# Weight addresses of a routed tile computed in one place, and the expert activation split into float16 halves before it is transposed

## What was changed

Four things change in the loop over tiles:

- The float32 activation `act32` (128 tokens x 192) is split into float16 halves before the transposes: ScalarE copies it to float16, VectorE subtracts in two pieces (64 and 128 columns). TensorE then makes three float16 transposes of 128 columns, where it made two float32 ones, and ScalarE takes all three out of PSUM in one copy of 384 columns. The two ScalarE copies (128 and 64 partitions) and the two VectorE subtractions from PSUM are gone.
- `experts_of` stands behind the gate and up matmuls of its tile instead of ahead of them.
- `pe.lower_ap` computes the addresses of a routed tile's weights ahead of the matmuls that use them: those of the down weights ahead of `turn_in`, those of the gate and up weights at the end of the tile before.
- On VectorE the picking of token numbers and shares (`share_pick`) is taken out of `turn_out` and stands behind the gate product. `gate` has one buffer instead of two.

The declarations of three new semaphores are left out of the diff.

```diff
--- before.py
+++ after.py
@@ -123,6 +123,7 @@
         counts, tiles, tile_end = carve(E), carve(E), carve(E)
         ended = [carve(E) for _ in range(2)]
         pad_row = carve(ROW // 2)
+        half_word = carve(I)
         matched, share, token = carve(DEEP * K), carve(DEEP), carve(DEEP).bitcast(i32)
 
         STAGED = PREP * (3 * H + HC * (I + IC))
@@ -131,11 +132,10 @@
         xg_words = [carve(ROW // 2) for _ in range(XG)]
         xg = [words.bitcast(f16) for words in xg_words]
         xT = [carve(H).bitcast(f16).rearrange("p (s c t) -> p s c t", s=2, c=HC) for _ in range(2)]
-        gate = [carve(I) for _ in range(2)]
+        gate = carve(I)
         act32 = [carve(I) for _ in range(2)]
-        aT_hi = [carve(P // 2).bitcast(f16) for _ in range(2)]
-        aT_lo = [carve(P // 2).bitcast(f16) for _ in range(2)]
-        aT_tail = [carve(P // 2).bitcast(f16) for _ in range(2)]
+        halves = [words.bitcast(f16) for words in (half_word, carve(I))]
+        aT = [carve(3 * P // 2).bitcast(f16).rearrange("p (n t) -> p n t", n=3) for _ in range(2)]
 
         sums = [[W[:, 2 * H * TS * (ACCS * b + n):2 * H * TS * (ACCS * b + n + 1)].bitcast(f32).rearrange("p (j h) -> p j h", j=TS)
                  for n in range(ACCS)] for b in range(NB)]
@@ -195,7 +195,7 @@
         psD = ps("psD", [P, 2, S])
         psX = [psT[0][:, 0:H].bitcast(f16), psT[1][:, 0:H].bitcast(f16)]
         psG = [psK, psQ]
-        psA = [psV, psT[2]]
+        psA = [bank[:, 0:3 * P // 2].bitcast(f16) for bank in (psV, psT[2])]
         psY = [psD[:, 0, 0:H], psD[:, 1, 0:H]]
 
 
@@ -668,12 +669,16 @@
                     share_out(NB - 1)
                 if a_tile(t):
                     act.wait_ge(gu_ready, t + 1)
-                    nc.scalar.activation(gate[t % 2], psG[t % 2][:, 0:I], ACT.Silu, scale=1 / WS).then_inc(silu_done, 1)
+                    if t >= 1:
+                        act.wait_ge(a_done, t)
+                    nc.scalar.activation(gate, psG[t % 2][:, 0:I], ACT.Silu, scale=1 / WS).then_inc(silu_done, 1)
                 if a_tile(t - 1):
                     u = (t - 1) % 2
                     act.wait_ge(a_turned, t)
-                    nc.scalar.activation(aT_hi[u], psA[u][:, 0:P], ACT.Copy).then_inc(aT_hi_done, 1)
-                    nc.scalar.activation(aT_tail[u][0:IC], psA[u][0:IC, P:2 * P], ACT.Copy).then_inc(aT_hi_done, 1)
+                    nc.scalar.activation(aT[u].rearrange("p n t -> p (n t)"), psA[u], ACT.Copy).then_inc(aT_done, 1)
+                if a_tile(t):
+                    act.wait_ge(a_done, t + 1)
+                    nc.scalar.activation(halves[t % 2][:, 0:I], act32[t % 2], ACT.Copy).then_inc(a_hi_done, 1)
                 if a_tile(t - 2):
                     if t == 2:
                         act.wait_ge(xrow_stored, 16 * NB)
@@ -984,6 +989,7 @@
             def turn_out(t):
                 dve.wait_ge(x_turned, t + 1)
                 nc.vector.tensor_copy(xT[t % 2].rearrange("p s c t -> p (s c t)"), psX[t % 2]).then_inc(xT_done, 1)
+            def share_pick(t):
                 if routed_tile(t):
                     if t - NT >= DEEP:
                         dve.wait_ge(y_done, t - DEEP + 1)
@@ -1006,12 +1012,14 @@
                     turn_out(t + 1)
                 if a_tile(t):
                     dve.wait_ge(silu_done, t + 1)
-                    nc.vector.scalar_tensor_tensor(act32[t % 2], psG[t % 2][:, I:GU], 1 / WS, gate[t % 2], ALU.mult, ALU.mult).then_inc(a_done, 1)
-                if a_tile(t - 1):
-                    u = (t - 1) % 2
-                    dve.wait_ge(aT_hi_done, 2 * t)
-                    nc.vector.tensor_tensor(aT_lo[u], psA[u][:, 0:P], aT_hi[u], ALU.subtract)
-                    nc.vector.tensor_tensor(aT_tail[u][IC:P], psA[u][0:IC, P:2 * P], aT_tail[u][0:IC], ALU.subtract).then_inc(aT_lo_done, 1)
+                    nc.vector.scalar_tensor_tensor(act32[t % 2], psG[t % 2][:, I:GU], 1 / WS, gate, ALU.mult, ALU.mult).then_inc(a_done, 1)
+                if a_tile(t + 1):
+                    share_pick(t + 1)
+                if a_tile(t):
+                    dve.wait_ge(a_hi_done, t + 1)
+                    both = halves[t % 2]
+                    nc.vector.tensor_tensor(both[:, I:2 * P], act32[t % 2][:, P:I], both[:, P:I], ALU.subtract).then_inc(a_split, 1)
+                    nc.vector.tensor_tensor(both[:, 2 * P:3 * P], act32[t % 2][:, 0:P], both[:, 0:P], ALU.subtract).then_inc(a_split, 1)
                 if t == 0:
                     place(NB - 1)
                 if t == 1:
@@ -1131,8 +1139,6 @@
                     turn_in(0)
                 if t == NT:
                     pe.wait_ge(late_lo, LATE_N)
-                if t + 4 >= NT and (t + 4 - NT) % BATCH == 0 and t + 4 < TILES:
-                    experts_of((t + 4 - NT) // BATCH)
                 if a_tile(t):
                     pe.wait_ge(xT_done, t + 1)
                     n = 0
@@ -1142,6 +1148,11 @@
                                                     start=(n == 0), stop=(n == 3 * HC - 1))
                             n += 1
                     last.then_inc(gu_ready, 1)
+                if t + 4 >= NT and (t + 4 - NT) % BATCH == 0 and t + 4 < TILES:
+                    experts_of((t + 4 - NT) // BATCH)
+                if routed_tile(t):
+                    for q in range(4):
+                        pe.lower_ap(weights(t, GUW + q * H, H))
                 if a_tile(t + 1):
                     turn_in(t + 1)
                 if t == 0:
@@ -1151,9 +1162,10 @@
                     pe.wait_ge(picks_ranked, NB)
                 if a_tile(t - 1):
                     u = (t - 1) % 2
-                    pe.wait_ge(a_done, t)
-                    nc.tensor.transpose(psA[u][:, 0:P], act32[u][:, 0:P], ident32[:, :])
-                    nc.tensor.transpose(psA[u][0:IC, P:2 * P], act32[u][:, P:I], ident32[:, :]).then_inc(a_turned, 1)
+                    pe.wait_ge(a_split, 2 * t)
+                    for n in range(3):
+                        last = nc.tensor.transpose(psA[u][:, n * P:(n + 1) * P], halves[u][:, n * P:(n + 1) * P], ident16[:, :])
+                    last.then_inc(a_turned, 1)
                 if t == 2:
                     pe.wait_ge(pads_ready, 2)
                 if t == 8:
@@ -1162,11 +1174,14 @@
                     pe.wait_ge(tables_done, 2)
                 if a_tile(t - 2):
                     u = t % 2
-                    pe.wait_ge(aT_lo_done, t - 1)
-                    parts = ((aT_hi[u], 0, P), (aT_tail[u], 1, P), (aT_lo[u], 0, P), (aT_hi[u], 2, P), (aT_tail[u], 3, P))
+                    pe.wait_ge(aT_done, t - 1)
+                    parts = ((0, 0, P), (1, 1, P), (2, 0, P), (0, 2, P), (1, 3, IC))
                     for n, (part, q, height) in enumerate(parts):
-                        last = nc.tensor.matmul(psY[u], part[0:height], weights(t - 2, GUW + q * H, H, height), start=(n == 0), stop=(n == len(parts) - 1))
+                        last = nc.tensor.matmul(psY[u], aT[u][0:height, part], weights(t - 2, GUW + q * H, H, height), start=(n == 0), stop=(n == len(parts) - 1))
                     last.then_inc(y_ready, 1)
+                if routed_tile(t + 1):
+                    for part in range(2 * HC):
+                        pe.lower_ap(weights(t + 1, part * GU, GU))
 
             def project(dst, st, c, which, acted, ready):
                 n = HC * st.b + c
```

More of the change, by code:

```diff
@@ L262, in moe_block @@
         gu_ready, silu_done, a_done = sem("gu_ready"), sem("silu_done"), sem("a_done")
-        a_turned, aT_hi_done, aT_lo_done = sem("a_turned"), sem("aT_hi_done"), sem("aT_lo_done")
+        a_hi_done, a_split = sem("a_hi_done"), sem("a_split")
+        a_turned, aT_done = sem("a_turned"), sem("aT_done")
         y_ready, y_done = sem("y_ready"), sem("y_done")
```

## The computation

```python
logits = xf @ router_w.T + router_b
top_vals, top_idx = jax.lax.top_k(logits, 4)
rw = softmax(top_vals) * 1.8
combine = einsum('tke,tk->te', one_hot(top_idx, E), rw)
g = silu(einsum('th,eih->tei', xf, gate_w))
u = einsum('th,eih->tei', xf, up_w)
routed = einsum('tei,ehi,te->th', g * u, down_w, combine)
shared = (silu(xf @ shared_gate_w.T) * (xf @ shared_up_w.T)) @ shared_down_w.T
out = x + routed + shared
```

## The kernel as it stood

| | |
|---|---|
| time, median of 3 runs | 776.65 us (776.46 to 776.68) |
| profiled execution, its own time | 774.66 us |
| profiled execution, span | 772.7 us |
| mean granted clock of TensorE | 0.916 |
| PE, TensorE matmuls | 613.1 us busy (79%) |
| PEld, its weight loads | 437.6 us (57%) |
| DVE, VectorE | 538.5 us (70%) |
| ACT, ScalarE | 359.8 us (47%) |
| POOL, GpSimd | 465.3 us (60%) |
| the chain that ended last | PE 55%, DVE 20%, DMA 7% of the span |
| PE busy from 480 to 560 us | 78.22 of 80 us at a granted clock of 1.00 |

### Its profile

One profiled execution on the slowest core, in us unless ns is written; L12 is line 12 of the kernel. 1 busy time (PEld: TensorE's weight loads), 2 busy tenths in 40 slices (PEclk: granted clock), 3 DMA queues, 4 the chain that ended last, 5 costly groups with the idle time before them and its releaser, 6 DMA issues.

```text
span 772.7 us, 15382 instructions
## 1 busy us (share of the span) xinstructions
PE 613.1 (79%) x4457; PEld 437.6 (57%) x4457; DVE 538.5 (70%) x1931; ACT 359.8 (47%) x1008; POOL 465.3 (60%) x401
## 2 busy tenths in 40 slices
PE   4898784886979548776679999999999999999300
PEld 2555553564656435544457777777777777777200
DVE  2889896989889867655556666666666666766263
ACT  1543534252443414535456566566566566656200
POOL 3232347666665757755417777777777777777500
PEclk9999998989899867998989999999999999999755
DMA  9636274754837628999558778777777777776699
GB/s 293 231 110 185 87 214 125 219 166 159 250 104 216 195 96 260 319 355 321 191 141 140 131 130 142 137 130 136 134 135 134 130 134 134 135 136 108 116 412 393
DMA packets 122738, 140.66 MB, mean 182 GB/s; under 512 B 22370, under 2 KB 112002, under 8 KB 122626
## 3 DMA queue, kind: packets, MB, share of 16 engines
q1 hardware_dynamic: 89952, 97.42, 41.9%
q0 software_dynamic: 29184, 38.82, 27.3%
q10 hardware_dynamic: 3522, 3.44, 1.3%
HBM read 74.88 MB, written 65.02 MB: 181 GB/s over the span
## 4 chain that ended last, share of the span: by engine, by line
PE 55%; DVE 20%; DMA 7%; SPq 7%; issue 4%; ACT 4%; POOL 3%; POOLq 0%; ACTq 0%; DVEq 0%
PE psD L1168 12%; PE psK L1141 12%; PE psQ L1141 11%; PE psT L1111 5%; DVE W L826 2%; SPq L508 2%; DVE arena L799 2%; DMA arena<-in_L_attn_x_dram 2%; DMA W<-acc_scratch 2%; DVE stats L780 2%; SPq L499 2%; PE psT L1061 2%; PE psT L1071 1%; DMA acc_scratch<-arena 1%; DVE W L810 1%
## 5 line engine op out<-in xcount | busy, mean ns | idle before, releaser
L649 POOL DMA_INDIRECT acc_scratch<-arena x160 | 248.5, 1553 | 97.3 <-DMA acc_scratch<-arena 32.6
L586 POOL DMA_INDIRECT xlist_scratch<-list_row,dest x128 | 130.3, 1018 | 65.5 <-issue 33.3
L986 DVE COPY arena<-psT 128x512 f16<-128x512 f16 x192 | 81.4, 424 | 120.9 <-PE psT L1111 120.1
L1168 PE MATMUL psD<-W,arena 128*128 (+1 forms) x960 | 138.0, 275 | 1.5 <-DVE arena L982 1.1
L1141 PE MATMUL psQ<-W,arena 128*128 (+1 forms) x576 | 112.7, 332 | 16.7 <-DVE arena L986 16.5
L1141 PE MATMUL psK<-W,arena 128*128 (+1 forms) x576 | 112.2, 331 | 16.8 <-DVE arena L986 10.6
L1168 PEld LDWEIGHTS psD<-W,arena 128*128 128x128 f16 x960 | 94.4, 99 | 12.0 <-DVE arena L982 1.3
L685 ACT ACTIVATE arena<-psD,arena 128x256 f32<-128x256 f32 x160 | 75.7, 473 | 19.2 <-PE psD L1168 1.1
L1141 PEld LDWEIGHTS psK<-W,arena 128*128 128x128 f16 x576 | 55.1, 98 | 51.9 <-issue 13.5
L1141 PEld LDWEIGHTS psQ<-W,arena 128*128 128x128 f16 x576 | 54.8, 98 | 49.1 <-DVE arena L986 17.9
L1111 PE MATMUL psT<-ident,arena 128*128 128x128 f16 x768 | 75.4, 221 | 0.0
(11 more groups left out here) (163 smaller groups left out, 1230.8 us busy)
## 6 DMA issues: line engine op xcount, KB each, us to landing
arena<-xlist_scratch SPq DMA_DIRECT2D x160, 136.0 KB
W<-acc_scratch SPq DMA_DIRECT2D x24, 512.0 KB, 12.7
acc_scratch<-arena SPq DMA_DIRECT2D x16, 512.0 KB, 4.9
arena<-in_w_late_dram SPq DMA_DIRECT2D x9, 640.0 KB, 5.9
arena<-in_L_attn_x_dram SPq DMA_DIRECT2D x10, 512.0 KB, 5.2
xlist_scratch<-arena SPq DMA_DIRECT2D x33, 136.0 KB
arena<-in_L_ffn_down_w_dram SPq DMA_DIRECT2D x23, 192.0 KB
list_row<-xrow_scratch SPq DMA_DIRECT2D x32, 136.0 KB, 5.2
```

Of the source, the lines that this page charges most:

```text
L586: nc.gpsimd.indirect_dma_start(xlist[:, :], bass.IndirectOffsetOnAxis(ap=dest[:, n:n + 1], axis=0), list_row[j % LISTS][:, :], None).then_ ...
L649: nc.gpsimd.indirect_dma_start(acc[t % ACCS][:, :], bass.IndirectOffsetOnAxis(ap=token[:, (t - NT) % DEEP:(t - NT) % DEEP + 1], axis=0), y ...
L986: nc.vector.tensor_copy(xT[t % 2].rearrange("p s c t -> p (s c t)"), psX[t % 2]).then_inc(xT_done, 1)
L1168: last = nc.tensor.matmul(psY[u], part[0:height], weights(t - 2, GUW + q * H, H, height), start=(n == 0), stop=(n == len(parts) - 1))
```

## Timing with the edit

Slower: a run takes 2.2% more time than it did.

| | before | after |
|---|---|---|
| time, median of 10 runs each | 776.66 us (772.69 to 781.35) | 794.64 us (790.64 to 798.39) |
| ratio | | 1.0223, 95% interval 1.0192 to 1.0254 |
| profiled execution, span | 772.7 us | 791.2 us |
| granted clock, mean | 0.916 | 0.913 |
| first to last scatter of a routed tile | 401.3 to 725.5, 324.2 us | 407.5 to 743.9, 336.4 us |

The kernel became slower by 2.2%, some 18 us. Of the 18.5 us between the two spans, 12.2 lie in the routed tiles, 3.6 in the shared ones, and 2.6 in the attention half, which the change doesn't touch: the six kernels of this document do the same work in that half, and in their profiled executions it took between 295.4 and 299.1 us.

The account below looks back on a forecast made before the run. TensorE was taken to set the pace of the routed part, 1.97 us a tile. From 776.65 us, 9.6 for the transposes and 8 for the address loads were taken off: 759 us, between 750 and 769.

Parts of the forecast that it names:

- The sum: Routed tile on TensorE: next gate matmul starts 0.05 to 0.1 us behind VectorE's copy, tile 1.97 to 1.89-1.92 us.
- The float16 transposes give back 0.06 us a tile: TensorE, routed tiles: three float16 transposes take 0.16 us against 0.22 for two float32; 0.06 us x 160 = 9.6 us.
- Address loads, 8 us: Every eighth tile waits 0.44 us for address loads; mostly hidden behind six queued matmuls, 0.4 us x 20 batches = 8 us.
- The other engines fit under the new pace: Routed tiles: ScalarE gets some 1.65 us a tile, VectorE loses a little, both under 1.9 us; GpSimd follows at 1.85 us.
- a whole tile of slack: Split activation on ScalarE and VectorE: has a whole tile before its transposes, so both engines fit under 1.9 us.
- late scatters: GpSimd: scatter 1.55 us plus 0.30 us between two, 1.85 us, just under the new pace; eats a little of the gain.
- the split chain: Gate, product, halves end after their transposes; TensorE waits 0.1 us beyond its gain in 192 tiles, about 785 us; slower 0.08.
- The shared tiles count 0: The 32 shared tiles are held by the late weights and by DMA, so 0 gain was counted there.

## Review

### Why the prediction was wrong

The prediction was 759 us, from 750 to 769, with a chance of 0.88 for faster; the kernel took 794.64 us and was slower. Most of the miss of 36 us is one step: the height of one matmul, some 28 us.

**The main cause.** The fifth down matmul of each tile was made 64 rows high (it sums over 64 partitions) where it had been 128, between four matmuls of 128 rows and the gate matmuls, also of 128. TensorE then loses 0.10 us going into it and 0.10 us coming out: starts lie 0.21 us apart at both sides, where 256-column matmuls of one height lie 0.11 apart. TensorE sets the pace of the routed tiles, so the tile took 2.12 us instead of the 1.91 it takes without this. The change with this one matmul put back to 128 rows took 765.08 us (ratio to before 0.9861); the kernel before with only this matmul cut to 64 rows took 806.5 us (1.0395).

The Trainium skill, page "TensorEngine Tiling (Array Packing)", section "Key Properties", says that changing the tiling mode drains TensorE. The list just above it there, in "Available Configurations", has arrays of 64 rows apart from those of the full 128. For the rows the trace agrees: when the changed kernel made its 64-row matmul twice in a row (810.06 us), the load of the second had no hole ahead of it, and the tile grew by 0.11 us only, from 2.12 to 2.23. The trace shows the hole and its length, and not what TensorE does in it. For the columns it shows no such price. The same list has 128x64 as a configuration of its own, and in the kernel before a float32 transpose that the profile calls 128*64 stands between a 128*128 one and the down matmuls:

```profile
562.32 0.28 PE L1155 MATMUL psT<-ident,arena 128*128 128x128 f32 x1
562.43 0.27 PE L1156 MATMUL psT<-ident,arena 128*64 128x128 f32 x1
562.54 0.71 PE L1168 MATMUL psD<-W,arena 128*128 x5
```

The starts are 0.11 us apart on both sides of it, as they are between 128*128 float32 transposes in the attention half:

```profile
27.85 0.27 PE L1076 MATMUL psT<-ident,arena 128*128 128x128 f32 x1
27.96 0.27 PE L1074 MATMUL psT<-ident,arena 128*128 128x128 f32 x1
```

**The step that failed.** The sum put the tile at 1.89 to 1.92 us and let the down matmuls stay at 0.55 us, as five matmuls of 256 columns before and after. They take 0.75 us. The diff had the line in which the height of the last went from `P` to `IC`; neither the list of what changes nor the prediction names it, and no way to a slower kernel was built on it. Why it was passed over is not on record. The matmul itself indeed lasts as long as the others (0.28 us against 0.27); what it costs stands between it and its neighbours.

**The float16 transposes give back 0.06 us a tile: right.** Three take 0.16 us where the two float32 ones took 0.22, and with the height put back the tile goes from 1.97 to 1.91 us.

**Address loads, 8 us: right in kind, near in size.** Moving the loads of a batch's weight addresses behind the gate matmuls, and computing the addresses ahead, was forecast to give 8 us. With this part alone the kernel took 769.58 us (ratio 0.9912, some 7 us). The stretch from first to last scatter fell by 8.0 us (324.2 to 316.2), and one batch of eight tiles from 16.55 to 16.00 us. The loads of a batch are not fully hidden: at the batch loads that were looked at, 0.24 us are left in this kernel and 0.31 in the one with the whole change and the full height.

**The other engines fit under the new pace: right in the routed tiles, for too generous a reason.** The pace of 1.91 us was reached only with the full height. There TensorE's gate matmuls started 0.10 us behind VectorE's copy, as forecast. But the activation, which was said to have a whole tile of slack, had 0.17 us left when its low halves ended. In the changed kernel itself, at 2.12 us, they ended 0.38 us before TensorE transposed them, and from 450 to 710 us its matmuls waited for no other engine. Nor do late scatters show: 159 distances of 1.91 us and 20 hitches of 0.31 come to an estimated 309.9 us, and the stretch took 309.7. So the strongest way to slower that was named, the split chain, was not the one, and its 785 us were nearer the outcome only by accident. Nor does that sum come out: 0.1 us in 192 tiles on top of 776.65, less 8 for the addresses, gives 788; 785 is what 160 tiles give.

**The shared tiles count 0: off by some 3 us.** From the first gate matmul to the first scatter the three kernels that split the activation took 109.5, 109.5 and 111.6 us, the three that don't 105.9, 106.4 and 106.5, whatever the height of the fifth matmul. That the split is the cause is argued from these six alone. Each is one profiled execution, and which wait grew there was not followed up.

**What the change is worth without the slip.** The forecast gain was 17.6 us. With the fifth matmul at 128 rows the stretch of the routed tiles shrank by 14.5 us (324.2 to 309.7) and the kernel by 1.4%, 10.9 us between the medians: the shared tiles took 3.6 us back in the profiled executions. That time, 765.08 us, would have lain within the range, 6 us above the forecast.

### What to carry to other kernels

When TensorE sets the pace, keep its matmuls at one height, even if that means multiplying rows that aren't needed: here 64 rows less cost 0.20 us a tile, and the full height costs nothing: 256-column matmuls in a row start 0.11 us apart at 128 rows, and a second one of 64 rows added 0.11 us as well. If short matmuls can't be avoided, put them next to each other, since only the passage costs. In a diff, read the shape of each operand on the bounding engine, not only the number and length of its instructions, and in a trace look at the distance from start to start and at idle time of the weight loads, as the length of one matmul and its busy share (PE was 80% busy after, 79% before) show nothing of such a loss.

### What the runs showed that was not expected

- A passage between a 128-row and a 64-row matmul costs 0.10 us at a granted clock of 1.00 (2.4 GHz), in either direction, with and without weight addresses from registers: the shared tiles, whose addresses are constants, show the same hole of 0.21 us ahead of the weight load. In the kernel before, cutting the height changed the stretch of the shared tiles only from 105.9 to 106.5 us, where 32 holes would make 6.7; they wait for other things, as for VectorE's copy in the kernel after (51.5 us in 22 places).
- At the lower clock level (granted 0.50, 1.2 GHz) the price hardly grows. In one tile of each, five down matmuls of full height take 1.07 us in the kernel before (392.78 to 393.85), and with the short one 1.32 us in the kernel after (397.71 to 399.03). That is 0.25 us for both passages against 0.20, while the matmuls themselves take twice as long (1.07 against 0.55).
- The 0.20 us hid something else: in the changed kernel the batch loads left no hitch (from 401.69 to 736.83 us its gate matmuls stand 2.12 or 2.13 us apart from tile to tile), and with the full height a hitch came back, 0.31 us at the one shown. So the height cost less than 160 x 0.21 = 34 us in the routed tiles: 26.7 in the changed kernel, and 26.4 in the kernel before. What the sequencer does in the 0.20 us was not looked at.

The down matmuls and the gate matmuls behind them at the lower clock, before and after:

```profile
392.78 1.27 PE L1168 MATMUL psD<-W,arena 128*128 128x256 f16 x5
393.85 1.20 PE L1141 MATMUL psK<-W,arena 128*128 x6
```

```profile
397.71 1.39 PE L1180 MATMUL psD<-W,arena 128*128 128x256 f16 x5
399.03 1.69 PE L1147 MATMUL psK<-W,arena 128*128 x6
```

The weight loads of a shared tile in the kernel after, with the hole:

```profile
379.22 0.37 PEld L1180 LDWEIGHTS psD<-W,arena 128*128 128x128 f16 x4
379.80 0.09 PEld L1180 LDWEIGHTS psD<-W,arena 64*128 64x128 f16 x1 [0.21 <-issue]
```
